# Graph convolutions on one core: byte-wide one-hot rows, earlier broadcasts, and gathers without pacing

**Trace summary.** One profiled execution on the slowest core, in us unless ns is written; L12 is line 12 of the kernel. 1 busy time (PEld: TensorE's weight loads), 2 busy tenths in 40 slices (PEclk: granted clock), 3 DMA queues, 4 the chain that ended last, 5 costly groups with the idle time before them and its releaser, 6 DMA issues. The chain is left out here.

```text
span 11222.4 us, 165683 instructions
## 1 busy us (share of the span) xinstructions
PE 9201.6 (82%) x41198; PEld 6632.1 (59%) x41198; DVE 9275.2 (83%) x14740; ACT 8280.7 (74%) x16314; POOL 8021.9 (71%) x6233
## 2 busy tenths in 40 slices
PE   5877888887878409997999488888799969988997
PEld 2333333333333107776888377777688858877886
DVE  8999999998999888885555599999588757876876
ACT  4887888887777408885888288888488848876885
POOL 5777777778888517776777677777277757776776
PEclk7777777776777659998999699999799989998998
DMA  3444444444544328886998111111399969987995
GB/s 124 184 175 179 180 180 183 183 181 175 174 173 177 142 109 299 298 302 203 287 286 270 46 47 46 46 45 44 98 330 332 326 194 327 328 287 237 332 326 190
DMA packets 756459, 2256.60 MB, mean 201 GB/s; under 512 B 278617, under 2 KB 426734, under 8 KB 679886
## 3 DMA queue, kind: packets, MB, share of 16 engines
q1 hardware_dynamic: 394718, 984.91, 25.4%
q10 hardware_dynamic: 161280, 1027.68, 25.3%
q0 software_dynamic: 200304, 242.20, 9.4%
HBM read 1321.84 MB, written 932.33 MB: 201 GB/s over the span
## 5 line engine op out<-in xcount | busy, mean ns | idle before, releaser
L612 POOL DMA_INDIRECT h<-in_x,idx x1568 | 2696.6, 1720 | 832.0 <-issue 449.1
L700 ACT ACTIVATE PX<-PX,h 128x16 f32<-128x16 f32 x12544 | 2509.6, 293 | 6.4
L637 PE MATMUL PS<-waug,efT 17*128 17x256 f32 x6272 | 961.9, 505 | 698.8 <-DVE e L712 672.7
L649 PE MATMUL PS<-M,minus_ident 128*128 128x512 f32 x1568 | 1365.7, 1021 | 72.4 <-DVE M L734 72.1
L2015 POOL DMA_INDIRECT myg<-node_table,mix x784 | 1136.0, 1449 | 397.9 <-issue 237.5
L2048 PE MATMUL PS<-mhr,lhs 128*128 128x392 f32 x6272 | 1247.3, 355 | 194.9 <-DVE lhs L2212 194.9
L2111 ACT ACTIVATE mhr<-mhb 128x1568 fp32r<-128x1568 bf16 x784 | 1142.1, 1505 | 276.1 <-DVE mhb L2202 246.5
L637 PEld LDWEIGHTS PS<-waug,efT 17*128 17x128 f32 x6272 | 566.7, 235 | 1276.1 <-DVE e L712 719.1
L2048 PEld LDWEIGHTS PS<-mhr,lhs 128*128 128x128 f32 x6272 | 1139.5, 192 | 278.8 <-ACT mhr L2111 217.7
L1528 PEld LDWEIGHTS PS<-every_weight,dstf 128*128 128x128 f32 x8960 | 1217.8, 191 | 136.6 <-DVE dstf L1660 38.1
L1528 PE MATMUL PS<-every_weight,dstf 128*128 128x144 f32 (+1 forms) x8960 | 1247.4, 282 | 26.5 <-DVE dstf L1660 26.1
(11 more groups left out here) (436 smaller groups left out, 20622.9 us busy)
## 6 DMA issues: line engine op xcount, KB each, us to landing
softmax_maxima<-M SPq DMA_DIRECT2D x196, 1024.0 KB, 4.0
softmax_denominators<-ST SPq DMA_DIRECT2D x196, 1024.0 KB
softmax_numerators<-ST SPq DMA_DIRECT2D x196, 1024.0 KB
one_hot_rows_of_sources<-r0hb ACTq DMA_DIRECT2D x224, 896.0 KB
r1hb<-one_hot_rows_of_sources ACTq DMA_DIRECT2D x224, 896.0 KB
c0hb<-one_hot_rows_of_sources ACTq DMA_DIRECT2D x224, 896.0 KB
c1hb<-one_hot_rows_of_sources ACTq DMA_DIRECT2D x224, 896.0 KB
c2hb<-one_hot_rows_of_sources ACTq DMA_DIRECT2D x224, 896.0 KB
```

The costliest lines, as they stand in the source:

```text
L612: PO.indirect_dma_start(h[b.k][:, at(q), :], None, io["x"], bass.IndirectOffsetOnAxis(ap=idx[b.k][:, q:q + 1], axis=0))\
L637: mm = PE.matmul((wm if message else wa)[:, at(q) - 4 * half, :], efT[b.k][row:row + D + 1, q // 4, :], waug[row:row + D + 1, C2 * message ...
L649: mm = PE.matmul(PS[0:CH, 4 + n, :], minus[:, :], M[b.k % 2][:, n::4, :], start=False, stop=True)
L700: act = S.activation(PX[b.k][:, 1, t, D * i:D * i + D], PX[b.k][:, 0, t, D * i:D * i + D], ACT.Copy, scale=h[b.k][:, t, i:i + 1])
```

**Timings so far.**

| what | value |
|---|---|
| median of 3 runs | 11245.2 us (11233.85 to 11256.52) |
| profiled execution, its own time | 11223.67 us |
| profiled execution, span | 11222.4 us |
| busy over the span: TensorE (matmul) | 9201.6 us, 82% |
| VectorE | 9275.2 us, 83% |
| ScalarE | 8280.7 us, 74% |
| GpSimd | 8021.9 us, 71% |
| widening, per convolution | 224 of 3.2 us each |
| hardware queue of one-hot rows | 161280 packets, 1027.68 MB |

**Reference program.**

```python
# second network, twice (8 edge types):
x_src = x[src]
msg = sum over r of where(edge_type == r, x_src @ W[r], 0)
agg = segment_sum(msg * norm[:, None], dst)
return agg + x @ root + bias

# fourth network, three times (8 edge attributes):
W = (edge_attr @ ew + eb).reshape(E, 16, 16)
msg = einsum('ei,eio->eo', x[src], W)
agg = segment_sum(msg, dst)
return agg + x @ rw + rb
```

**Modification.** The one-hot rows are bytes in SBUF and in HBM, so that the same space holds eight groups, and each is loaded eight groups ahead. The broadcasts have four buffers and are loaded two blocks ahead. The gathers' waits for masks, weighings and widenings are left out; the wait for the buffer's last reader stays. One small buffer now shares its place with another.

```diff
-        hots_d = dram("one_hot_rows_of_sources", (NBC * HG // 2, 128, 2, KT, 512), BF16)
+        hots_d = dram("one_hot_rows_of_sources", (NBC * HG // 2, 128, 2, KT, 512), U8)
...
-        cc_row = sb("chain_keep_row", [128, CH])
...
+        cc_row = blockdiag[:, :, :].rearrange("p g o -> p (g o)")
...
-                    ra.append(sb(f"{name}ra{k}", [128, 2048], I16, early))
...
                 for k in range(4):
-                    hb.append(sb(f"{name}hb{k}", [128, 2 if make else 1, KT, 512], BF16, early))
+                    ra.append(sb(f"{name}ra{k}", [128, 2048], I16, early))
+                for k in range(4):
+                    hb.append(sb(f"{name}hb{k}", [128, 2, KT, 512], U8, early))
...
             def load_high(b, half):
-                if due(n := groups(b.on(-1), 4 * half + 4)):
+                if due(n := groups(b.on(-2), 4 * half + 4)):
...
-                    SP.dma_start(ra[half][64 * h:64 * h + 64, :], of.to_broadcast([64, 2048])).then_inc(h_ra[half].sem, 16)
+                    SP.dma_start(ra[2 * b.k + half][64 * h:64 * h + 64, :], of.to_broadcast([64, 2048]))\
+                        .then_inc(h_ra[2 * b.k + half].sem, 16)
...
                     for q in range(NG):
-                        n = q // 3 - 3
-                        paced = ((h_mk, n), (h_sel, n - LAG + 1), (h_cv, n + 2))[q % 3]
-                        if due(n := groups(b, paced[1])):
-                            PO.wait_ge(*paced[0].at(n))
-                            PO.nop(nofuse=True)
...
-                if due(n := groups(b, q - 3)):
+                if due(n := groups(b, q - HG + 1)):
                     S.wait_ge(*h_cv.at(n))
-                S.dma_start(hb[q % 4][:, 0, :, :], stored_rows(b, q)).then_inc(h_ld[q % 4].sem, 16)
+                S.dma_start(hb[q // 2][:, q % 2, :, :], stored_rows(b, q)).then_inc(h_ld[q].sem, 16)
...
-                        S.wait_ge(*h_ld[q % 4].at(b.count(32, 16 * (q // 4) + 16)))
+                        S.wait_ge(*h_ld[q].at(b.count(16, 16)))
...
                         if nx:
-                            load_rows(nx, p + 4)
+                            load_rows(nx, p + HG)
```

More of the change, by code:

```diff
@@ L9 @@
 BF16 = mybir.dt.bfloat16
+U8 = mybir.dt.uint8
 F32R = mybir.dt.float32r
@@ L1348, in program @@
         c_ix, c_co, c_st = pair("c_ix"), pair("c_co"), pair("c_st")
-        h_ra, h_rb = pair("h_ra"), pair("h_rb")
+        h_ra, h_rb = [sem(f"h_ra{k}") for k in range(4)], pair("h_rb")
         c_ix, c_co, c_st, h_ra, h_rb = ([Since(x) for x in two_] for two_ in (c_ix, c_co, c_st, h_ra, h_rb))
@@ L1354, in program @@
         c_gs = [[Since(x) for x in pair(n)] for n in ("c_typed_rows", "c_rows")]
-        h_ld = [Since(x) for x in l_st]
-        for x in h_ld:
-            x.base = 32 * NB0 // U0
+        h_ld = [Since(x) for x in l_st + l_ms]
+        for k, x in enumerate(h_ld):
+            x.base = (32 if k < 4 else 16) * NB0 // U0
         LOOP = dict(n=NBC, tb=TBC)
@@ L1468, in first @@
                         load_low(b.on(1), half)
-                        load_high(b.on(1), half)
                 def body(b):
@@ L1473, in body @@
                     if more:
+                        load_high(b.on(2), 0)
+                        load_high(b.on(2), 1)
                         load_ix(b.on(2))
@@ L1479, in body @@
                         load_co(b.on(2))
-                        load_high(b.on(2), 0)
                         load_low(b.on(2), 1)
-                        load_high(b.on(2), 1)
                 loop(SP, body, **LOOP, first=first, last=store_sums)
@@ L1575, in widen @@
                     else:
-                        S.wait_ge(*h_ld[q % 4].at(b.count(32, 16 * (q // 4) + 16)))
+                        S.wait_ge(*h_ld[q].at(b.count(16, 16)))
                     if due(n := groups(b, q - 1)):
                         S.wait_ge(*h_g.at(n))
-                    S.activation(hot_[q % 2][:, :, :], hb[q // 2 if make else q % 4][:, q % 2 if make else 0, :, :], ACT.Copy)\
+                    S.activation(hot_[q % 2][:, :, :], hb[q // 2][:, q % 2, :, :], ACT.Copy)\
                         .then_inc(h_cv.sem, 1)
@@ L1655, in mask @@
                     if q % 4 == 0:
-                        V.wait_ge(*h_ra[q // 4].at(b.count(32, 32)))
+                        V.wait_ge(*h_ra[2 * b.k + q // 4].at(b.slot(32, 32)))
                     V.wait_ge(*h_g.at(groups(b, q + 1)))
@@ L1659, in mask @@
                         V.wait_ge(*h_sel.at(n))
-                    V.scalar_tensor_tensor(out=mx[q % (1 + LAG)][:, :], in0=ra[q // 4][:, 512 * (q % 4):512 * (q % 4) + 512],
+                    V.scalar_tensor_tensor(out=mx[q % (1 + LAG)][:, :], in0=ra[2 * b.k + q // 4][:, 512 * (q % 4):512 * (q % 4) + 512],
                                            scalar=pick_row[:, 0:1], in1=PS[:, 4 + q % 2, :],
@@ L1840, in prepare @@
                 load_ix(b.on(1))
+                for half in TWO:
+                    load_high(b.on(1), half)
                 for k in TWO:
                     load_co(b.on(k))
-                for q in range(4):
+                for q in range(HG):
                     load_rows(b, q)
@@ L1869, in whole @@
                 for of in h_ra:
-                    of.base += 32 * NBC
+                    of.base += 32 * NBC // 2
                 for of in make * h_rb:
                     of.base += 16 * NBC
-                for of in h_ld:
-                    of.base += 32 * NBC
+                for of in h_ld[0:4] if make else h_ld:
+                    of.base += 32 * NBC if make else 16 * NBC
                 for of in c_g:
```

**Outcome.** Run time went up by 0.54%.

The changed kernel takes 11307.4 us (median; 11276.73 to 11333.27), and the kernel before, on the same chip, 11248.39 us (11220.91 to 11267.18). The ratio is 1.0054, with a 95% interval of 1.004 to 1.0068: about 59 us, or 0.5%, slower.

A forecast was written before the change was run, and what follows sets the result against it. TensorE was taken to hold the pace almost everywhere, with VectorE close behind in the first convolution. 11245 + 100 (comparisons into bytes) - 45 (gathers, last three convolutions) = 11300 us, slower by 0.5%; range 11180 to 11390.

The forecast's parts named there:

- both terms of the sum: Whole kernel: +100 us in the first convolution, -45 us in the last three, added to 11245 us.
- the price of one comparison: First convolution, VectorE: a comparison into bytes takes 0.69 us, 0.21 us more; 784 of them make 165 us.
- What the stage makes of it: First convolution: VectorE needs 988 us, some 60 us of old waits stay, the stage takes about 1050 us, +100 us.
- The gain from the gathers: Last three convolutions: gathers issued sooner and half the bytes of one-hot rows save 15 us each, 45 us in all.
- some 40 us of waiting for groups: Fourth convolution, GpSimd: only some 40 us of waiting to give up, which limits the gain to 15 us a convolution.
- half the bytes were expected to make late gathers land sooner: Last three convolutions: half the bytes of one-hot rows, with gathers issued sooner, should end the waits for late gathers.
- TensorE, which the forecast took to hold the pace: Five convolutions on edges: TensorE holds the pace almost everywhere, busy 906.60 of 929 us in the fourth.
- The broadcasts two blocks ahead: Earlier broadcasts: nothing counted for them.

**Why the prediction was right, and where its terms were off.**

The direction and the size came out (11300 us forecast, 11307.4 us measured), but both terms of the sum were too large: a loss of 100 us was forecast in the convolution that makes the one-hot rows, and 63 us was measured; a gain of 45 us was forecast in the last three, and 7 us was measured. The two errors cancelled: that the total came within 8 us was luck. That it came out slower was not: this rests on the price of one comparison, which came out nearly as forecast.

**The main cause.** In the convolution that makes the one-hot rows, VectorE's 784 comparisons take 743 ns (median) where they took 480 ns, because they write bytes and no longer 2-byte values; that made VectorE the engine that sets the pace (996.18 of 1007.5 us busy), and the stage 63 us longer. With the bytes alone, on another chip, the kernel took 11182.01 us against 11125.08 us, 57 us more, and the whole change cost 59 us. The Trainium skill, "VectorE: DVE Perf Modes", section "What auto-detection actually checks", says that VectorE runs an operation with one source at a doubled rate through two ports if source and destination are in SBUF and their shapes allow it, and at the fourfold rate only if, besides, every tensor is of 16 bits. This trace agrees: the comparison into bytes fell to a middle rate. At 0.51 ns an element, the slope of the one-source float operations here, 1024 elements are 0.52 us, which leaves 0.22 us of the 743 ns as a fixed part; operations on 1024 elements of two float tensors take 1219 ns in the same kernel.

**The price of one comparison: nearly right.** It was estimated at 0.69 us from the slope between two float operations, 0.21 us more than before, 165 us in all; its record measured 0.74 us, 0.26 us more. The records grew by 209 us in all, but VectorE's busy time by 178 us, 0.23 us a comparison, mostly because records of neighbouring instructions overlap. The busy time was forecast at 988 us in the stage and measured 996 us.

**What the stage makes of it: too large.** The forecast left 60 us of VectorE's old waits beside its work, so 1050 us; 1007.5 us was measured. The 178 us of added work were taken mostly from idle time: 126.7 us of it fell to 11.3 us, and 178.3 - 115.4 = 62.9 us is what the stage grew. 106 of the 125 us of VectorE's old waits were for TensorE's results, because TensorE was the slower of the two, and the rest for gathered rows. Once VectorE is the slower, both lie ready when it comes for them: 11 us of these waits was left.

**The gain from the gathers: nearly absent.** 45 us was forecast for the last three convolutions, from gathers that are issued sooner and rows of half the bytes. 7 us was measured, no more than these stages scatter by, and taking out the gathers' waits alone gave nothing (11125.31 against 11125.08 us). Two steps failed. First, GpSimd's idle time of 246.7 us in the fourth convolution was read as 204 us of fixed gaps and some 40 us of waiting for groups. The 40 us was one idle stretch of 42.2 us ahead of the first gather, cut into the count by the edge of the stretch; between the gathers there was only the fixed gap, so there was nothing for the change to take away. The sum tells it, as 723.7 us busy and 246.7 us idle are 970.4 us, more than the 929 us of the stretch, and so does the row with the waits (us in all, times, longest):

```profile
POOL c1yg L1502 <- issue: 232.7, 626, 42.2
```

Second, half the bytes were expected to make late gathers land sooner. The DMA engines' share fell from 0.98 to 0.74, and VectorE's wait for gathers in the fourth convolution stayed (70.8 and 72.9 us): the gathers were late because GpSimd issued them late, 24 x (1.075 + 0.305) = 33.1 us for each block of 28, where TensorE alone needs 32.2 us. So TensorE, which the forecast took to hold the pace, did not quite hold it in these stages. With 20 gathers a block in place of 24, in a run that leaves a sixth of the gathered rows out of the sums, each of the three stages fell from about 920 to 901 us, with TensorE busy all but 0.4 us, and VectorE no longer waited for gathers.

**The broadcasts two blocks ahead: nothing, as forecast.** The trace of the kernel before shows no mask that waited for a broadcast, and no widening that waited for its rows to be loaded. Neither the earlier broadcasts nor the loads eight groups ahead were run alone; the bytes leave about 2 us to the rest of the change, less than the runs scatter.

**What stays open.** Why a gather takes 0.94 us at best but 1.075 us in the mean was not tried. The longest ones stand beside an operation of VectorE that reads two tensors in SBUF, the scan: in the fourth convolution of the changed kernel the 27 gathers that overlap mostly with a scan take 2.31 us in the mean, 37 us more in all than they would at 0.94 us. The 230 that overlap with nothing on VectorE, or mostly with the product of TensorE's result and the coefficients, take 0.94 us. One gather took 2.18 us while a scan of 2.02 us ran:

```profile
9709.04 2.18 POOL L1499 DMA_INDIRECT c1yg<-node_table,c1ix  x1 [0.30 <-issue]
```

```profile
9708.44 2.02 DVE L1767 TENSOR_TENSOR_SCAN c1run<-c1kp,c1run 128x896 f32<-128x896 f32 x1
```

The Trainium skill, "GPSIMD Engine Reference", section "8. Key points", names contention between GpSimd and VectorE on the interfaces to SBUF that they share, with operations of VectorE in a two-port mode or with two inputs in SBUF. This trace fits it, with the 2.31 us beside the scan. It fits no cause in the DMA engines, since the mean stayed at 1.077 and 1.075 us when their share fell by a quarter. No run here took that operation away.

**What to carry to other kernels.**

In this kernel half the bytes saved no time, since no stage waited for them, and writing them cost the engine that makes them. Before a type is narrowed, look at the element rate of the producing operation and at how much idle time that engine has left. Work added to an engine first fills its waits for the engine that was ahead of it; the stage grows by the rest, here 63 of 178 us. Before a wait is taken out, divide the idle time ahead of that kind of instruction by its count: if each has only the fixed gap, the engine never waited, and the wait is worth nothing. If the busy time and the gaps then add up to the stage, as here, the issue rate itself is the limit. Idle time ahead of the first one belongs to the stage before and is taken off.

**What the runs showed of the hardware.**

- Transfers at 0.98 of the DMA engines' time and 322 GB/s didn't delay the fourth convolution measurably: at 0.74 and 211 GB/s it was 3.2 us shorter, the others that read the rows 0.6 to 3.5 us.
- ScalarE's widening takes as long from bytes as from bf16: 3.20 us for 3584 elements in both.
- A gather that GpSimd issues has about 0.30 us ahead of it whether or not a wait that is already met stands in front of it; with the waits left out the kernel took 11125.31 us for 11125.08 us.
- In the first convolution GpSimd's gathers took 715 us after and 748 us before, although VectorE's comparisons beside them grew longer. With the bytes alone they took 738 us, and with only their waits left out 747 us; the runs don't show why.
- The kernel before took 11248 us on one chip and 11125 us on the other. In the profiles most of the difference lies ahead of the first convolution, where VectorE waited 198 and 215 us for gathered rows in two profiles on the one, and 90 to 96 us in three profiles of the other kernels on the other.
